# A fused recommender tower: GpSimd's table look-ups spread between its subtractions and run three chunks ahead, stores placed behind the load of the chunk before

## The chip, the cores and the metric

One NeuronCore of one Trainium2 chip runs one program. The metric is the device time in microseconds (us). TensorE is called PE here, VectorE DVE, ScalarE ACT, GpSimd POOL, and SyncE SP; SP issues nearly all plain DMAs.

## The reference

A batch of 512 samples has 32 ids each. Each id picks a row of 16 floats from its own table. Three cross layers of 128 channels follow, all in fp32, then a small MLP:

```python
for i in range(3):
    z = (x0[:, :, None, :] * h[:, None, :, :]).reshape(B, F * G, E)
    y = relu(einsum('oc,bce->boe', Ws[i], z) + bs[i][None, :, None])
    x_keep, h = (y[:, :half], y[:, half:]) if i != 2 else (y, y)
    xs.append(x_keep)
z = sum(concatenate(xs, axis=1), axis=2)
h = concatenate([z, dense_ctx], axis=1)
h = maximum(h @ W_top1 + b_top1, 0.0)
h = maximum(h @ W_top2 + b_top2, 0.0)
y = h @ W_top3
```

Layer 0 multiplies the fields by themselves; layers 1 and 2 multiply the 32 fields by 64 channels of the layer before. So the work is products (elementwise) that a matmul then sums.

## The kernel before

**Chunks and steps.** The batch goes in 16 chunks (`CHUNKS`) of 32 samples, 512 columns of sample times embedding. Step s does layer 1 of chunk s (called `layer` 0 in the code, 8 groups of two tiles), then the first cross layer of chunk s+1 (`layer0`, two groups and a diagonal part), then layer 2 of chunk s-1 (`layer` 1, 8 groups). There are 17 steps. Every engine has its own program, written in this order by hand; semaphores tie them together. Steps in the middle run in a hardware loop of three steps (`over_steps`), the first two and the last few are written out.

**A group.** DVE makes a product of 128x1024 (L473). In groups of kind P (4 of 16), PE takes it as fp32. In the others, ACT rounds it to a high part (L586), the low part is the difference, and PE does three fast fp32r matmuls per tile (L713 to L715). The subtraction is DVE's for kind D (4 groups, L481) and POOL's for kind S (8 groups, four in each layer; L390, `take_low`). There are four buffers each for the rough products, the high parts and the low parts of kind S, one each of kind D. PE takes the groups of layer 1 in the order 1, 0, 3, 2, 4, 7, 5, 6; group 5, the last of kind S, is the last but one.

**ACT's order.** In layer 2, ACT first waits until PE has used all eight groups of layer 1 (`s_used[0]`), drains a bank into `kept` (L555), and only then rounds group 0 of layer 2. Behind its third rounding comes `bring_near` (L594), which waits for `x_still` and the first part of the next chunk's x, and frees DVE's products for `layer0` (L452, L458).

**How x comes in.** POOL computes row numbers (`number_rows`, L374) and issues 8 indirect DMAs (`look_up`, L380) into `emb`, which has three slots (`SLOTS`). SP writes `emb` three times to DRAM (`scratch`, L289, `store_all`), then reads it back in rotated windows into `x_rot` (L302, `load`), which has three slots too: four DMAs of 384 KB for the first 6 tiles (`PART`), four of 640 KB for the rest. `x_still` (L309), 256 KB, is the chunk unrotated, repeated in four blocks of partitions; it has one buffer, which PE reads at the end of `layer0`.

In step s, POOL does four subtractions of layer 1, the 8 look-ups for chunk s+2, then four subtractions of layer 2. Step 0 looks up chunk 3, step 1 nothing, steps 2 to 13 look up chunks 4 to 15. SP takes a chunk at a time: it waits until `layer0` of the chunk before is done, then for the gather, stores, waits for the store, issues `x_still`, and loads both parts.

Of the kernel before, what the change touches and what calls it, by code (L numbers as in the profile page):

```python
# [46 lines left out]
JC = BC // Q  # L47
CHUNKS = B // BC
S0 = [0, 8, 1, 9]
T = F * G // P  # L50
# [4 lines left out]
GT = 2  # L55
NG = T // GT
NG0 = T0 // GT + 1
# [6 lines left out]
OF = {kind: [x for x in ALL if KINDS[x[0]][x[1]] == kind] for kind in "PSD"}  # L64
# [12 lines left out]
SLOTS = 3  # L77
STEPS = CHUNKS + 1
LAST_STEP = STEPS - 1
assert (STEPS - 5) % SLOTS == 0  # L80

PART = 6
PART_0 = 8
# [33 lines left out]
def made(c, layer, g):  # L117

    return NG * c + g + 1
# [21 lines left out]
def dlrm_tower(nc, ids, tables, dense, w0a, w0b, w0d, w_plain, w_split, cin_bias,  # L141
               top1, top1d, top2, bias2, top3, scratch, out):
    with ExitStack() as ctx:
# [6 lines left out]
        def sem(name):  # L150
            return ctx.enter_context(nc.semaphore(name))
# [5 lines left out]
        x_still = sb("x_still", [P, C])  # L157
# [43 lines left out]
        s_rows = sem("s_rows")  # L201
        s_gather = [sem(f"s_gather{k}") for k in range(SLOTS)]
        s_store = sem("s_store")
# [3 lines left out]
        s_x = [[sem(f"s_x{a}{b}") for b in range(2)] for a in range(SLOTS)]  # L207
# [9 lines left out]
        s_made = [sem("s_made1"), sem("s_made2")]  # L217
# [4 lines left out]
        s_used = {-1: sem("s_used0"), 0: sem("s_used1"), 1: sem("s_used2")}  # L222
# [15 lines left out]
        def over_steps(eng, step):  # L238

            for s in range(2):  # L240
                step(s, 0, s, s)
            with eng.Fori(0, (STEPS - 5) // SLOTS) as j:
                for s in range(2, 2 + SLOTS):
                    step(j * SLOTS + s, j + s // SLOTS, s % SLOTS, None)
            for s in range(STEPS - 3, STEPS):
                step(s, s // SLOTS, s % SLOTS, s)

        def bank(c, layer):
# [13 lines left out]
        def stored(c):  # L262

            return 16 * (REPS * (c + 1) - 1)

        def still(c):

            v = scratch[c, 0:F, :]
            return bass.AP(v.tensor, v.offset, [[0, Q], [C, F], [1, C]])
# [6 lines left out]
        @block.sync  # L276
        def _(sp):
            sp.dma_start(ids_sb[:, :], ids).then_inc(s_ids, 16)
            sp.dma_start(w0_sb[:, :, :], w0a).then_inc(s_w0, 16)
            sp.dma_start(w0t_sb[:, :, :], w0b).then_inc(s_w0, 16)  # L280
            sp.dma_start(w0d_sb[SHIFT16, :], w0d).then_inc(s_w0, 16)
            sp.dma_start(cb_sb[:, :], cin_bias).then_inc(s_cb, 16)
            sp.dma_start(w_stage, w_split).then_inc(s_stage, 16)
            sp.dma_start(wp_sb[:, :, :, :], w_plain).then_inc(s_wp, 16)

            def store(c, k, reps=range(REPS), done=s_store):

                for rep in reps:
                    sp.dma_start(scratch[c, F * rep:F * rep + F, :].rearrange("r (q n) -> q r n", q=Q),  # L289
                                 emb[:, k, :, :].rearrange("p j e -> p (j e)")).then_inc(done, 16)  # L290

            def store_all(c, i, k):

                sp.wait_ge(s_gather[k], 16 * JC * (i + 1))
                store(c, k)

                sp.wait_ge(s_store, stored(c))

            def load(c, k, t0, t1, done):

                for q in range(Q):
                    sp.dma_start(x_rot[F * q:F * q + F, k, t0:t1, :],  # L302
                                 windows(c, S0[q] + 2 * t0, t1 - t0)).then_inc(done, 16)

            def fetch(c, i, k, part, prior):

                t0, t1 = ((0, PART), (PART, T))[part]
                if part == 0:
                    sp.dma_start(x_still[:, :], still(c)).then_inc(s_x[k][0], 16)  # L309
                if prior:  # L310

                    sp.wait_ge(s_made[1], made(c - SLOTS, 1, t1 // GT - 1))
                load(c, k, t0, t1, s_x[k][part])


            sp.wait_ge(s_gather[0], 16 * JC)
            store(0, 0, range(2))

            sp.wait_ge(s_store, stored(0))
            sp.dma_start(x_still[:, :], still(0)).then_inc(s_start[0], 16)  # L320
            load(0, 0, 0, GT, s_start[0])
            load(0, 0, GT, T0 + 1, s_start[1])
            load(0, 0, T0 + 1, PART_0, s_x[0][0])
            store(0, 0, range(2, REPS), s_store3)

            sp.wait_ge(s_gather[1], 16 * JC)
            store(1, 1)

            sp.wait_ge(s_store3, 16)
            load(0, 0, PART_0, T, s_x[0][1])  # L330

            sp.wait_ge(s_store, stored(1))

            sp.wait_ge(s_used[-1], NG0)
            fetch(1, 0, 1, 0, False)
            fetch(1, 0, 1, 1, False)
            store_all(2, 0, 2)
            sp.wait_ge(s_used[-1], NG0 * 2)
            fetch(2, 0, 2, 0, False)

            sp.wait_ge(s_wlow, 1)
            fetch(2, 0, 2, 1, False)
            with sp.Fori(1, CHUNKS // SLOTS) as i:
                for k in range(SLOTS):

                    sp.wait_ge(s_used[-1], NG0 * (i * SLOTS + k))
                    store_all(i * SLOTS + k, i, k)
                    fetch(i * SLOTS + k, i, k, 0, True)
                    fetch(i * SLOTS + k, i, k, 1, True)
            for c in range(CHUNKS // SLOTS * SLOTS, CHUNKS):  # L350
                sp.wait_ge(s_used[-1], NG0 * c)
                store_all(c, c // SLOTS, c % SLOTS)
                fetch(c, c // SLOTS, c % SLOTS, 0, True)
                fetch(c, c // SLOTS, c % SLOTS, 1, True)

            sp.wait_ge(s_made[1], NG * (MLP_AFTER + 1))
            for dst, src in ((top1_sb, top1.rearrange("(k p) n -> p k n", p=P)), (top1d_sb, top1d),
                             (top2_sb, top2.rearrange("(k p) n -> p k n", p=P)),
                             (top3_sb[:, :], top3), (b2_sb[:, :], bias2), (dense_sb, dense)):
                sp.dma_start(dst, src).then_inc(s_top, 16)  # L360
            sp.wait_ge(s_ysb, len(LOTS))
            sp.dma_start(out, y_sb).then_inc(s_out, 16)
            sp.wait_ge(s_out, 16)

        @block.gpsimd
        def _(pool):
            def number_rows(c, k, prior=True):

                if prior:

                    pool.wait_ge(s_store, stored(c - SLOTS))
                    if isinstance(c, int):
                        pool.wait_ge(s_store3, 16)
                nc.gpsimd.tensor_tensor(rows_sb[:, k, :], ids_sb[:, bass.ds(c * JC, JC)], base_sb,  # L374
                                        ALU.add).then_inc(s_rows, 1)

            def look_up(k):

                for j in range(JC):
                    nc.gpsimd.indirect_dma_start(  # L380
                        out=emb[:, k, j, :], out_offset=None, in_=tables,
                        in_offset=bass.IndirectOffsetOnAxis(ap=rows_sb[:, k, j:j + 1], axis=0),
                    ).then_inc(s_gather[k], 16)

            def take_low(c, layer, g):

                at = slot("parts S", layer, g)

                pool.wait_ge(s_high[layer], high_done(c, layer, g))
                nc.gpsimd.tensor_tensor(low["S"][:, at, :, :], rough[:, slot("rough S", layer, g), :, :],  # L390
                                        high["S"][:, at, :, :].bitcast(F32), ALU.subtract).then_inc(s_low["S"][layer], 1)

            def step(s, i, k, edge):

                ahead = 3 if edge == 0 else 2 if edge is None else 0
                k2 = (k + ahead) % SLOTS
                if ahead:
                    number_rows(s + ahead, k2)
                if edge != LAST_STEP:
                    s_groups = [g for l, g in OF["S"] if l == 0]  # L400
                    for g in s_groups:
                        if ahead and g == s_groups[-1]:

                            pool.wait_ge(s_rows, s + ahead + 1)
                        take_low(s, 0, g)
                if ahead:
                    look_up(k2)
                if edge != 0:
                    for g in [g for l, g in OF["S"] if l == 1]:
                        take_low(s - 1, 1, g)  # L410

            pool.wait_ge(s_ids, 16)
            for c in range(SLOTS):
                number_rows(c, c, False)

                pool.wait_ge(s_rows, c + 1)
                look_up(c)
            assert STEPS - 4 + 2 == CHUNKS - 1
            over_steps(pool, step)

        @block.vector
# [448 lines left out]
```

## Time and profile before

| | us |
|---|---|
| median of 3 runs (606.78 to 607.64) | 607.19 |
| profiled execution, span | 604.0 |
| PE busy | 511.2 |
| DVE busy | 440.1 |
| POOL busy | 430.8 |
| ACT busy | 288.0 |
| DMA queue of SP, share of 16 engines' span | 64.5% |

The span of the profiled execution is 604.0 us, and 3.2 us of the median lie around it. PE is the busiest engine; the share of busy time alone doesn't say which wait ends last. The steps between `layer0` of chunk 2 (PE at 104.27 us) and `layer0` of chunk 15 (519.87 us) all follow one pattern.

### The profile page before, as it was taken

The numbers are of one execution on the slowest core, as the hardware profiler recorded it, in microseconds if no ns is written. First come the engines' busy times: TensorE is split into PE (matmuls) and PEld (weight loads), VectorE is DVE, ScalarE is ACT, GpSimd is POOL, SyncE is SP. The second block draws the span as 40 slices with busy tenths as digits, with TensorE's granted clock in tenths as the row PEclk, the third lists the DMA queues.
The fourth block names the chain that finished last, engine by engine and source line by source line (L and its number), as shares of the span: only waits on it lengthen the run. The fifth ranks groups of instructions, "written<-read, shape, count | busy, mean of one in ns | idle before, by whom it ended". The sixth has DMA issues, their size and how long they took to land.

```text
span 604.0 us, 5933 instructions
## 1 busy us (share of the span) xinstructions
PE 511.2 (85%) x1674; PEld 315.9 (52%) x1674; DVE 440.1 (73%) x407; ACT 288.0 (48%) x329; POOL 430.8 (71%) x276
## 2 busy tenths in 40 slices
PE   0474836999898897989798889888997989899998
PEld 0223324665555473747374656556474647475656
DVE  2144527979696978989696969696979879794750
ACT  2032204747364644647282827364555647382540
POOL 6765413888878796979698877879697969292460
PEclk9996876999999998999899999999899989999997
DMA  5779585493949596876959394939586786920000
GB/s 184 155 168 200 120 183 113 75 210 76 201 84 206 104 165 139 155 153 120 188 106 201 77 207 87 201 78 195 116 168 134 144 166 128 178 77 0 1 0 0
DMA packets 49538, 79.49 MB, mean 132 GB/s; under 512 B 5043, under 2 KB 13907, under 8 KB 49398
## 3 DMA queue, kind: packets, MB, share of 16 engines
q1 hardware_dynamic: 45430, 78.29, 64.5%
q0 software_dynamic: 4096, 1.06, 1.5%
q8 instruction: 6, 0.10, 0.1%
q14 instruction: 6, 0.05, 0.0%
HBM read 76.18 MB, written 3.15 MB: 131 GB/s over the span
## 4 chain that ended last, share of the span: by engine, by line
POOL 35%; DMA 25%; PE 14%; issue 14%; SPq 7%; DVE 3%; ACT 2%; POOLq 0%; ACTq 0%; DVEq 0%
POOL low_S L390 20%; POOL emb L380 14%; DMA emb<-in_tables,rows_sb 10%; DMA x_rot<-scratch 9%; DMA scratch<-emb 5%; SPq L302 3%; SPq L289 3%; PE side L776 2%; PE y L703 1%; PE y L713 1%; PE y L715 1%; PE y L714 1%; PE side L703 1%; POOL rows_sb L374 1%; PE side L713 1%
## 5 line engine op out<-in xcount | busy, mean ns | idle before, releaser
L390 POOL TENSOR_TENSOR low_S<-rough,high_S 128x1024 fp32r<-128x1024 f32 x128 | 304.0, 2397 | 116.6 <-ACT high_S L586 116.5
L586 ACT ACTIVATE high_S<-rough 128x1024 fp32r<-128x1024 f32 x128 | 135.4, 1058 | 103.7 <-DVE rough L473 102.3
L380 POOL DMA_INDIRECT emb<-in_tables,rows_sb x128 | 121.4, 949 | 36.9 <-issue 35.1
L675 PE MATMUL side<-prod,w_sb 128*128 128x512 f32 x128 | 72.2, 716 | 37.2 <-DVE prod L452 37.2
L473 DVE TENSOR_TENSOR rough<-x_rot,side 128x1024 f32<-128x1024 f32 x64 | 77.6, 1213 | 17.0 <-ACT side L555 9.7
L481 DVE TENSOR_TENSOR low_D<-rough_d,high_D 128x1024 fp32r<-128x1024 f32 x64 | 78.2, 1222 | 12.2 <-ACT high_D L586 11.8
L452 DVE TENSOR_TENSOR prod<-x_rot,side 128x1024 f32<-128x1024 f32 x30 | 35.3, 1218 | 70.6 <-ACT side L594 70.6
L473 DVE TENSOR_TENSOR rough<-x_rot,h 128x1024 f32<-128x1024 f32 x64 | 77.7, 1215 | 1.7 <-ACT h L555 1.3
L586 ACT ACTIVATE high_D<-rough_d 128x1024 fp32r<-128x1024 f32 x64 | 65.7, 1026 | 22.4 <-DVE rough_d L473 16.0
L713 PE MATMUL side<-high_S,w_high 128*128 128x512 f32 x120 | 59.4, 495 | 15.4 <-POOL low_S L390 15.4
L675 PEld LDWEIGHTS side<-prod,w_sb 128*128 128x128 f32 x128 | 27.5, 225 | 75.3 <-DVE prod L452 37.3
L703 PE MATMUL y<-prod,wp_sb 128*128 128x512 f32 x136 | 65.7, 605 | 0.3 <-DVE prod L473 0.3
L703 PE MATMUL side<-prod,wp_sb 128*128 128x512 f32 x120 | 56.9, 597 | 0.0
L594 ACT ACTIVATE side<-x_still 128x512 f32<-128x512 f32 x15 | 9.0, 601 | 98.1 <-DMA x_rot<-scratch 98.1
L713 PE MATMUL y<-high_S,w_high 128*128 128x512 f32 x136 | 54.2, 399 | 0.3 <-POOL low_S L390 0.3
L714 PE MATMUL y<-low_S,w_high 128*128 128x512 f32 x136 | 53.4, 393 | 0.0
L715 PE MATMUL y<-high_S,w_low 128*128 128x512 f32 x136 | 53.3, 392 | 0.0
L713 PE MATMUL y<-high_D,w_high 128*128 128x512 f32 x68 | 33.6, 494 | 18.2 <-DVE low_D L481 18.2
L715 PE MATMUL side<-high_S,w_low 128*128 128x512 f32 x120 | 47.5, 396 | 0.0
L714 PE MATMUL side<-low_S,w_high 128*128 128x512 f32 x120 | 47.3, 394 | 0.0
L703 PEld LDWEIGHTS y<-prod,wp_sb 128*128 128x128 f32 x136 | 24.2, 188 | 31.8 <-issue 29.8
L488 DVE TENSOR_REDUCE feat<-kept 128x512 f32 (+1 forms) x32 | 21.8, 680 | 24.0 <-ACT kept L555 24.0
(66 smaller groups left out, 712.3 us busy)
## 6 DMA issues: line engine op xcount, KB each, us to landing
x_rot<-scratch SPq DMA_DIRECT2D x60, 640.0 KB, 19.2
x_rot<-scratch SPq DMA_DIRECT2D x60, 384.0 KB
x_still<-scratch SPq DMA_DIRECT2D x16, 256.0 KB
scratch<-emb SPq DMA_DIRECT2D x48, 64.0 KB
emb<-in_tables,rows_sb POOLq DMA_INDIRECT x128, 7.9
x_rot<-scratch SPq DMA_DIRECT2D x4, 512.0 KB, 9.0
x_rot<-in_w_split SPq DMA_DIRECT2D x1, 1536.0 KB, 7.0
x_rot<-scratch SPq DMA_DIRECT2D x8, 192.0 KB, 6.3
```

The costliest lines, as they stand in the source:

```text
L380: nc.gpsimd.indirect_dma_start(out=emb[:, k, j, :], out_offset=None, in_=tables, in_offset=bass.IndirectOffsetOnAxis(ap=rows_sb[:, k, j:j ...
L390: nc.gpsimd.tensor_tensor(low["S"][:, at, :, :], rough[:, slot("rough S", layer, g), :, :], high["S"][:, at, :, :].bitcast(F32), ALU.subtr ...
L452: nc.vector.tensor_tensor(prod[:, slot("P", -1, g), :, :], x_rot[:, k, GT * g:GT * g + GT, :], twice(near), ALU.mult).then_inc(s_made0, 1)
L473: nc.vector.tensor_tensor(dst, x_rot[:, (k - layer) % SLOTS, GT * g:GT * g + GT, :], twice(h[layer][:, :]), ALU.mult).then_inc(s_made[laye ...
L481: nc.vector.tensor_tensor(low["D"][:, at, :, :], rough_d[:, :, :], high["D"][:, at, :, :].bitcast(F32), ALU.subtract).then_inc(s_low["D"][ ...
L488: nc.vector.tensor_reduce(feat[:, n, bass.ds(c * BC, BC)], kept[:, n, :].rearrange("p (b e) -> p b e", e=E), AX.X, ALU.add).then_inc(s_fea ...
L586: nc.scalar.activation(high[kind][:, slot(f"parts {kind}", layer, g), :, :], src, ACT.Copy).then_inc(s_high[layer], 1)
L675: mm = nc.tensor.matmul(y[0][:, :], w0_sb[:, GT * g + t, :], prod[:, slot("P", -1, g), t, :], start=g == 0 and t == 0, stop=False)
L703: mm = nc.tensor.matmul(total, wp_sb[:, OF["P"].index((l, g)), t, :], prod[:, slot("P", l, g), t, :], start=start and t == 0, stop=stop an ...
L713: nc.tensor.matmul(total, w_hi, hi, start=start and t == 0, stop=False)
L714: nc.tensor.matmul(total, w_hi, lo, start=False, stop=False)
L715: mm = nc.tensor.matmul(total, w_lo, hi, start=False, stop=stop and t == GT - 1)
```

## The change

Three things change.

1. POOL looks up chunk s+3 in step s, in every step from 0 to 12. The look-ups stand between the subtractions: none behind the first of a step, one behind each of the next six, two behind the eighth. In step 0, which has only four subtractions, it is 2, 3 and 3 behind the second to the fourth.
2. SP, for chunk c: wait for its store; wait until DVE has used the slot's first six tiles; load the first part; wait for `layer0` of chunk c-1; issue `x_still`; wait for the rest of the slot; load the second part. Then it waits for the gather of chunk c+1 and issues its store, without waiting for `layer0`.
3. At the start, `x_still` of chunk 2 stands behind both loads of chunk 2, and the store of chunk 3 behind that. The loop runs over steps 2 to 10; the last six steps are written out.

```diff
-            def fetch(c, i, k, part, prior):
-                t0, t1 = ((0, PART), (PART, T))[part]
-                if part == 0:
-                    sp.dma_start(x_still[:, :], still(c)).then_inc(s_x[k][0], 16)
-                if prior:
-                    sp.wait_ge(s_made[1], made(c - SLOTS, 1, t1 // GT - 1))
-                load(c, k, t0, t1, s_x[k][part])
+            def fetch(c, k):
+                sp.wait_ge(s_store, stored(c))
+                sp.wait_ge(s_made[1], made(c - SLOTS, 1, PART // GT - 1))
+                load(c, k, 0, PART, s_x[k][0])
+                sp.wait_ge(s_used[-1], NG0 * c)
+                sp.dma_start(x_still[:, :], still(c)).then_inc(s_x[k][0], 16)
+                sp.wait_ge(s_made[1], made(c - SLOTS, 1, NG - 1))
+                load(c, k, PART, T, s_x[k][1])
...
-                    sp.wait_ge(s_used[-1], NG0 * (i * SLOTS + k))
-                    store_all(i * SLOTS + k, i, k)
-                    fetch(i * SLOTS + k, i, k, 0, True)
-                    fetch(i * SLOTS + k, i, k, 1, True)
+                    fetch(i * SLOTS + k, k)
+                    store_all(i * SLOTS + k + 1, i + (k + 1) // SLOTS, (k + 1) % SLOTS)
...
+                for n, group in enumerate(groups):
+                    if ahead and n == 1:
+                        pool.wait_ge(s_rows, c + 1)
+                    take_low(*group)
+                    if ahead and n:
+                        look_up(k, range(JC * (n - 1) // (len(groups) - 1), JC * n // (len(groups) - 1)))
```

POOL, in the loop, before: from the last subtraction of layer 1 to the last of layer 2 (`s_high1` and `s_high2` count ACT's roundings of the two layers).

```order
L389 REGISTER_ALU [waits s_rows]
L390 TENSOR_TENSOR low_S<-rough,high_S 128x1024 [waits s_high1]
L380 DMA emb<-in_tables,rows_sb 128x16 x8
L389 ISA
L390 TENSOR_TENSOR low_S<-rough,high_S 128x1024 [waits s_high2]
L389 REGISTER_ALU
L390 TENSOR_TENSOR low_S<-rough,high_S 128x1024 [waits s_high2]
```

The same place in the changed kernel:

```order
L392 REGISTER_ALU
L393 TENSOR_TENSOR low_S<-rough,high_S 128x1024 [waits s_high1]
L383 DMA emb<-in_tables,rows_sb 128x16
L392 ISA
L393 TENSOR_TENSOR low_S<-rough,high_S 128x1024 [waits s_high2]
L383 DMA emb<-in_tables,rows_sb 128x16
L392 REGISTER_ALU
L393 TENSOR_TENSOR low_S<-rough,high_S 128x1024 [waits s_high2]
L383 DMA emb<-in_tables,rows_sb 128x16
```

One look-up now stands between the two layers where eight stood; the other seven stand behind other subtractions.

SP, at the start, before: the store of chunk 2 and its loads (10 tiles are the second part).

```order
L289 DMA scratch<-emb 4x32x128 [waits s_gather2]
L289 DMA scratch<-emb 4x32x128 x2
L309 DMA x_still<-scratch 128x1x512 [waits s_used0,s_store]
L302 DMA x_rot<-scratch 32x6x512 x4
L302 DMA x_rot<-scratch 32x10x512 [waits s_wlow]
L302 DMA x_rot<-scratch 32x10x512 x3
```

The same place in the changed kernel:

```order
L289 DMA scratch<-emb 4x32x128 [waits s_gather2]
L289 DMA scratch<-emb 4x32x128 x2
L300 DMA x_rot<-scratch 32x6x512 [waits s_store]
L300 DMA x_rot<-scratch 32x6x512 x3
L300 DMA x_rot<-scratch 32x10x512 [waits s_wlow]
L300 DMA x_rot<-scratch 32x10x512 x3
L347 DMA x_still<-scratch 128x1x512 [waits s_used0]
L289 DMA scratch<-emb 4x32x128 [waits s_gather0]
L289 DMA scratch<-emb 4x32x128 x2
```

`x_still` of chunk 2 has moved from the front of the batch to its end, and the store of chunk 3 follows it.

## Rows read from the trace of the kernel before

**Rows 1.** The chain that ended last, in order of time: start us, us, what.

```profile
253.69 2.36 POOL low_S L390
...
264.96 6.75 DMA emb<-in_tables,rows_sb
...
273.42 2.85 DMA scratch<-emb
...
278.82 13.26 DMA x_rot<-scratch
...
320.25 0.96 POOL emb L380
```

**Rows 2.** Stretches: length, busy us (instructions) by engine, clock, DMA share, GB/s.

```profile
104.27:132.33 28.06, 28.06 (x99) 18.26 (x98) 22.70 (x21) 17.41 (x20) 22.90 (x13) 1.00 0.67 127
104.27:519.87 415.60, 380.39 (x1275) 238.92 (x1274) 347.10 (x321) 228.66 (x261) 339.33 (x212) 0.98 0.75 144
```

**Rows 3.** Timeline of POOL: start, us, instruction, [idle before <- what ended it].

```profile
256.20 0.96 POOL L380 DMA_INDIRECT emb<-in_tables,rows_sb  x1 [0.15 <-issue]
257.47 0.94 POOL L380 DMA_INDIRECT emb<-in_tables,rows_sb  x1 [0.30 <-issue]
...
264.96 0.94 POOL L380 DMA_INDIRECT emb<-in_tables,rows_sb  x1 [0.30 <-issue]
265.91 2.38 POOL L390 TENSOR_TENSOR low_S<-rough,high_S 128x1024 fp32r<-128x1024 f32 x1
...
277.23 0.20 POOL L374 TENSOR_TENSOR rows_sb<-ids_sb 128x8 int32<-128x8 int32 x1
277.39 9.47 POOL L390 TENSOR_TENSOR low_S<-rough,high_S 128x1024 fp32r<-128x1024 f32 x4
287.01 0.96 POOL L380 DMA_INDIRECT emb<-in_tables,rows_sb  x1 [0.15 <-issue]
```

**Rows 4.** Timelines of PE, ACT and POOL around `layer0` of chunk 2.

```profile
104.27 3.59 PE L675 MATMUL side<-prod,w_sb 128*128 128x512 f32 x8
...
104.46 0.68 ACT L555 ACTIVATE kept<-side,cb_sb 64x512 f32<-64x512 f32 x1 [7.95 <-PE side L715]
105.17 1.06 ACT L586 ACTIVATE high_S<-rough 128x1024 fp32r<-128x1024 f32 x1
...
106.30 2.37 POOL L390 TENSOR_TENSOR low_S<-rough,high_S 128x1024 fp32r<-128x1024 f32 x1 [7.57 <-ACT high_S L586]
```

**Rows 5.** Timeline of PE: twelve fast matmuls lie between these two starts.

```profile
269.07 0.50 PE L713 MATMUL y<-high_D,w_high 128*128 128x512 f32 x1 [1.55 <-DVE low_D L481]
...
271.95 0.39 PE L713 MATMUL y<-high_S,w_high 128*128 128x512 f32 x1
```

**Rows 6.** Timelines of SP and ACT at the load of chunk 2.

```profile
76.02 4.92 SPq L302 DMA_DIRECT2D x_rot<-scratch  x8
...
90.32 0.60 ACT L594 ACTIVATE side<-x_still 128x512 f32<-128x512 f32 x1 [13.65 <-DMA x_rot<-scratch]
```

**Rows 7.** DMA issues of one window each, 78.4:78.9 and 80.5:81: count, KB, us to landing.

```profile
x_rot<-scratch SPq DMA_DIRECT2D x1, 640.0 KB, 13.8
...
x_rot<-scratch SPq DMA_DIRECT2D x1, 640.0 KB, 22.2
```

**Rows 8.** Stretches, columns as in rows 2: the end of that batch, and three stores alone.

```profile
94.00:96.00 2.00, 0.00 (x0) 0.00 (x0) 1.85 (x2) 2.00 (x3) 1.97 (x1) 0.50 1.07 205
...
98.00:100.00 2.00, 2.00 (x5) 1.22 (x4) 2.00 (x2) 0.00 (x0) 0.74 (x1) 0.50 0.30 65
...
68.00:74.00 6.00, 6.00 (x20) 3.41 (x19) 3.08 (x3) 2.37 (x3) 0.62 (x1) 1.00 0.27 61
```

**Rows 9.** Timeline of DVE: products of `layer0`, then of layer 2.

```profile
292.82 2.35 DVE L452 TENSOR_TENSOR prod<-x_rot,side 128x1024 f32<-128x1024 f32 x2 [6.05 <-ACT side L594]
...
298.18 1.22 DVE L473 TENSOR_TENSOR rough_d<-x_rot,h 128x1024 f32<-128x1024 f32 x1
```

**Rows 10.** Timeline of PE: `layer0` of two chunks, a later fast matmul.

```profile
230.12 5.37 PE L675 MATMUL side<-prod,w_sb 128*128 128x512 f32 x8 [3.44 <-DVE prod L452]
...
260.86 3.70 PE L675 MATMUL side<-prod,w_sb 128*128 128x512 f32 x8 [0.60 <-DVE prod L452]
...
528.00 0.50 PE L713 MATMUL y<-high_D,w_high 128*128 128x512 f32 x1 [1.49 <-DVE low_D L481]
```

More of the change, by code:

```diff
@@ L79 @@
 LAST_STEP = STEPS - 1
-assert (STEPS - 5) % SLOTS == 0
+assert (STEPS - 8) % SLOTS == 0
 PART = 6
@@ L241, in over_steps @@
                 step(s, 0, s, s)
-            with eng.Fori(0, (STEPS - 5) // SLOTS) as j:
+            with eng.Fori(0, (STEPS - 8) // SLOTS) as j:
                 for s in range(2, 2 + SLOTS):
                     step(j * SLOTS + s, j + s // SLOTS, s % SLOTS, None)
-            for s in range(STEPS - 3, STEPS):
+            for s in range(STEPS - 6, STEPS):
                 step(s, s // SLOTS, s % SLOTS, s)
@@ L295, in store_all @@
                 store(c, k)
-                sp.wait_ge(s_store, stored(c))
             def load(c, k, t0, t1, done):
@@ L332, in _ @@
             sp.wait_ge(s_store, stored(1))
+            load(1, 1, 0, PART, s_x[1][0])
             sp.wait_ge(s_used[-1], NG0)
-            fetch(1, 0, 1, 0, False)
-            fetch(1, 0, 1, 1, False)
+            sp.dma_start(x_still[:, :], still(1)).then_inc(s_x[1][0], 16)
+            load(1, 1, PART, T, s_x[1][1])
             store_all(2, 0, 2)
+            sp.wait_ge(s_store, stored(2))
+            load(2, 2, 0, PART, s_x[2][0])
+            sp.wait_ge(s_wlow, 1)
+            load(2, 2, PART, T, s_x[2][1])
             sp.wait_ge(s_used[-1], NG0 * 2)
[L339 to L343, printed above, removed]
+            sp.dma_start(x_still[:, :], still(2)).then_inc(s_x[2][0], 16)
+            store_all(3, 1, 0)
+            with sp.Fori(1, (CHUNKS - 1) // SLOTS) as i:
                 for k in range(SLOTS):
-                    sp.wait_ge(s_used[-1], NG0 * (i * SLOTS + k))
-                    store_all(i * SLOTS + k, i, k)
-                    fetch(i * SLOTS + k, i, k, 0, True)
-                    fetch(i * SLOTS + k, i, k, 1, True)
[L350 to L354, printed above, removed]
+                    fetch(i * SLOTS + k, k)
+                    store_all(i * SLOTS + k + 1, i + (k + 1) // SLOTS, (k + 1) % SLOTS)
+            for c in range((CHUNKS - 1) // SLOTS * SLOTS, CHUNKS):
+                fetch(c, c % SLOTS)
+                if c + 1 < CHUNKS:
+                    store_all(c + 1, (c + 1) // SLOTS, (c + 1) % SLOTS)
             sp.wait_ge(s_made[1], NG * (MLP_AFTER + 1))
@@ L375, in number_rows, with look_up @@
                                         ALU.add).then_inc(s_rows, 1)
-            def look_up(k):
-                for j in range(JC):
+            def look_up(k, js):
+                for j in js:
                     nc.gpsimd.indirect_dma_start(
@@ L393, in step @@
             def step(s, i, k, edge):
-                ahead = 3 if edge == 0 else 2 if edge is None else 0
-                k2 = (k + ahead) % SLOTS
+                c, ahead = s + SLOTS, edge is None or edge + SLOTS < CHUNKS
+                groups = [(s, 0, g) for l, g in OF["S"] if l == 0 and edge != LAST_STEP]
+                groups += [(s - 1, 1, g) for l, g in OF["S"] if l == 1 and edge != 0]
                 if ahead:
[L398 to L410, printed above, removed]
+                    number_rows(c, k)
+                for n, group in enumerate(groups):
[4 more added lines that the diff above has]
+                        look_up(k, range(JC * (n - 1) // (len(groups) - 1), JC * n // (len(groups) - 1)))
             pool.wait_ge(s_ids, 16)
@@ L416, in _ @@
                 pool.wait_ge(s_rows, c + 1)
-                look_up(c)
-            assert STEPS - 4 + 2 == CHUNKS - 1
+                look_up(c, range(JC))
             over_steps(pool, step)
```

## The prediction, made before the changed kernel had run

> **What bounds the kernel now.** I read the chain that ended last first [rows 1]. Between the start and the last steps it repeats a ring over two steps: a subtraction of layer 1 ends, the eight look-ups start at 256.20 us, the last one lands 6.75 us behind its start at 264.96, the stores land at 276.27, the first part of the load lands at 292.08, DVE's products follow, and the look-ups of two steps later start at 320.25. That is 64.05 us for two steps. Second, the stretches [rows 2]: `layer0` of chunk 2 starts at 104.27 and that of chunk 15 at 519.87, 13 steps in 415.6 us, 31.97 us each. One of these steps (104.27 to 132.33) PE went through without a gap: 28.06 us is what PE needs. So each step has 3.9 us that are not PE's work, and the ring through look-ups, store and load holds them.
>
> **Loads leave the ring.** In the changed kernel a gather is issued a step earlier, and the first part of a load may start when DVE has done the third product of layer 2, which is 298.18 + 1.22 - 292.82 = 6.6 us behind the start of the `layer0` products of the chunk before [rows 9]. It lands within some 14 us (13.26 from the last of the four issues, rows 1), 21 us behind those products, and is wanted about 32 behind them. `x_still` follows `layer0` and the first part, ahead of the second. So I cost the loads in the steps at nothing; the cover is 11 us. If it were gone, a step would cost what it costs now. The wait on `x_still` stands ahead of the second part and of the next store in SP's queue. The store of chunk c+1 needs the last of the spread look-ups (some 17 us behind `layer0`, from the ring below), 6.75 us to land and 4.6 for issue and store (271.71 to 276.27): 28.6 us, against about 37 at which the load that needs it may start. Covered too.
>
> **What is late next: POOL's new order.** POOL's own prices [rows 3]: four subtractions in 9.47 us, 2.37 each; a look-up behind a subtraction costs 0.15 + 0.96 = 1.11, a second one directly behind it 1.24; the row numbers 0.16. A step of the changed kernel is 8 x 2.37 + 6 x 1.11 + 2.35 + 0.16 = 28.1 us of work, as much as PE's. But POOL can't run on without a stop. ACT rounds the first group of layer 2 only after PE has used all groups of layer 1 and the bank is drained. From the end of these groups on PE (where `layer0` begins when nothing is missing) to POOL's subtraction it is 106.30 - 104.27 = 2.03 us [rows 4]. And PE can't finish layer 1 before POOL has subtracted its last group, which is the last but one on PE: 12 fast matmuls from then, 271.95 - 269.07 = 2.88 us [rows 5], and 0.04 for the hand-over. From the end of POOL's last subtraction of layer 1 to its first of layer 2 there are therefore at least 0.04 + 2.88 + 2.03 = 4.95 us.
>
> Today the eight look-ups stand exactly there: 256.20 to 265.90 with 0.15 ahead, 9.85 us, and the subtraction follows with no wait [rows 3]. They hide that gap. Spread out, one look-up stands there, and the other seven stretch the rest of POOL's round, which now closes over a single step:
>
> - 8 subtractions: 18.96
> - 5 single look-ups, between groups of layer 2 and of the next layer 1: 5.55
> - the pair behind the last group: 2.35
> - row numbers: 0.16
> - the gap, with one look-up inside: 4.95
>
> The round is 31.97 us. By coincidence it is the step of today to the hundredth. Without a wait anywhere else it can't be shorter; the spread of the prices (2.25 to 2.42 for a subtraction) makes it 31.6 to 32.4. DVE is busy 347.10 / 13 = 26.7 us in a step, ACT 17.6 [rows 2], so neither sets it.
>
> **The steps.** Look-ups end with step 12, so `layer0` of chunks 3 to 13 comes in 11 rounds of 31.97 = 351.7 us. The next round lacks two look-ups, 31.97 - 2.22 = 29.75, the last one all: PE's own 28.06. Sum 409.5 instead of 415.6: -6.1 us.
>
> **The start.** `x_still` of chunk 2 is now the last of the batch. Today ACT's copy waits until 90.32 us for the first part and `x_still` [rows 6]. The eight loads are issued in 4.92 us from 76.02, so the last at about 80.5. In order of issue their second parts land 13.8 to 22.2 us behind their issue, the last at 102.7 [rows 7]. DMA activity shows why: it is full until about 98, then about a quarter of the engines (share 0.30) works on to 102; the same quarter (0.27) carries three stores alone [rows 8]. `x_still` has the same form as a store, four blocks, and rides with that quarter. Moved to the end it can't shorten the queue, so it lands at about 102.7 instead of before 90.3. ACT stands in front of that copy; behind it are the hand-over of layer 1 of chunk 0, the `kept` drains and the roundings that POOL and PE wait for. Everything after shifts by +12.4 us. Bounds: 0 (it lands with the first part as today) and 14 (its own 256 KB added to the tail). I take 12.4, since the bytes ahead of it are the same.
>
> The Trainium skill has this on the page "DMA: Bandwidth & Descriptors", section "Why a DMA increments its semaphore by 16 and not by 1": a copy is split over the largest number of engines up to 16 that divides the slowest dimension of both sides, which gives 4 for this one. The share of 0.27 above agrees.
>
> **The end.** From `layer0` of chunk 15 on there are no look-ups and no loads: 604.0 - 519.87 = 84.1 us. One wait of 1.49 us at 528.00, due to DVE having come late through the load [rows 10], falls away: -1.5.
>
> **Sum.** +12.4 - 6.1 - 1.5 = +4.8 us: a span of 608.8. The profiled execution's 604.0 stands 3.2 below the median of 607.19, so the time is 612.0 us.
>
> **Rivals.**
>
> *`x_still` isn't last* (0.12). The loads of 640 KB do end in order of issue, but that shows nothing on a DMA of a different form behind them. If its quarter of the engines served it early, the 12.4 us fall away: 599.6, faster than before. The same page, section "Queues, rings and completion order", says that completion is not in order of issue across DMAs of one engine; by that rule, `x_still` could be complete at the old time, and the total would be this rival's. The landing times above do not bear it out.
>
> *POOL's gap closes* (0.08). If ACT could round the first group of layer 2 earlier than the chain above says, POOL would run at its 28.1 us of work: 11 x (31.97 - 28.1) = 42.6 us less, 569. Against it: POOL waited 7.57 us at 106.30 with nothing else to do, and ACT's rounding came 0.71 behind the drain.
>
> *PE's clock falls* (0.07, slower still). PE would idle 3.9 us in a step, in two or three pieces. After an idle time of 3.44 us the four products of `layer0` took 5.37 us, after 0.60 only 3.70 [rows 10]; 1.49 us at 528.00 left the next matmul at full pace. If pieces of about 1.9 us lower it, a step costs up to 1.67 more: 11 x 1.67 = 18.4, 630.
>
> *The loads stay on the ring* (0.05): the change doesn't free them, for instance because `x_still` waits behind the first part on its quarter of the engines. Then the 13 steps cost 415.6 as today, and only the start moves: 607.19 + 12.4 = 619.6.
>
> *The round is shorter by 0.3 to 0.5 us* (0.10): 12.0 - 4.4, about 607.6, no change that can be told.
>
> **How the numbers follow.** The forecast has 0.58. Its own range is 607.5 to 617, from 31.6 to 32.4 a round. A measurement of this kernel can tell 0.2%, 606.0 to 608.4, from no change. Faster: 0.12 and 0.08, and 0.03 of the shorter round: 0.23. Same: 0.07 of the shorter round and 0.05 of the forecast: 0.12. Slower: 0.65. The range 599 to 620 takes in the first rival and the one at 619.6 and leaves out those at 569 and 630, 0.15, and with the forecast's own tails some 0.2.
>
> **What would show it.** ACT's copy of chunk 2 at about 102.7 instead of 90.32; if it stands near 90, the first rival holds. POOL idle 3.5 to 4 us once in a step, ahead of the first subtraction of layer 2, ended by ACT's rounding, and not ahead of others. PE waiting in layer 1 for POOL's low parts, which it hardly does today. ACT's copy no longer waiting for DMAs in the steps. `layer0` of successive chunks 31.6 to 32.4 apart; 28 to 29 apart would say that my gap is wrong, and an uneven pattern that the loads still matter.

## Result, and the profile after

The changed kernel takes 609.88 us (median of 5 runs, 609.86 to 611.94), the kernel before in the same runs 606.78 (606.26 to 607.64): a ratio of 1.0059, with a 95% interval of 1.0042 to 1.0076. It is slower by 0.6%, and the whole interval lies beyond the 0.2% that the prediction named as what can be told. The forecast was 612.0, its range 599 to 620.

The page of the changed kernel: span, busy times, the chain that ended last by engine and by line, and two groups of instructions (busy us, mean ns | idle before, releaser).

```profile
span 608.9 us, 5779 instructions
PE 509.2 (84%) x1674; PEld 310.2 (51%) x1674; DVE 442.6 (73%) x407; ACT 285.7 (47%) x329; POOL 433.1 (71%) x276
POOL 48%; PE 21%; issue 17%; DMA 8%; SPq 5%; ACT 1%; POOLq 0%; DVE 0%; ACTq 0%
L393 POOL TENSOR_TENSOR low_S<-rough,high_S 128x1024 fp32r<-128x1024 f32 x128 | 304.8, 2390 | 132.5 <-ACT high_S L584 131.2
L383 POOL DMA_INDIRECT emb<-in_tables,rows_sb x128 | 125.3, 979 | 26.0 <-issue 23.3
```

Busy times have hardly changed, but the chain has. In the kernel before, the ring held a gather, a store and a load in every two steps [rows 1]. Now DMA's 8% stand only in the start. Behind it, in most rounds, the chain stays on POOL and counts a wait of 3.8 us in each as "issue". In the rounds at 439 and 471 us it follows what POOL waits for: from POOL's last subtraction of layer 1 to PE, to ACT and back to POOL (start us, us, what).

```profile
465.21 2.40 POOL low_S L393
...
467.64 0.50 PE side L711
...
471.41 1.07 ACT high_S L584
...
472.54 2.37 POOL low_S L393
```

From the end of the one subtraction (467.61) to the start of the other it is 4.93 us.

The timeline of POOL through one round, the answer to [rows 3]:

```profile
271.76 2.38 POOL L393 TENSOR_TENSOR low_S<-rough,high_S 128x1024 fp32r<-128x1024 f32 x1
274.30 0.96 POOL L383 DMA_INDIRECT emb<-in_tables,rows_sb  x1 [0.16 <-issue]
279.10 2.38 POOL L393 TENSOR_TENSOR low_S<-rough,high_S 128x1024 fp32r<-128x1024 f32 x1 [3.84 <-ACT high_S L584]
281.61 0.96 POOL L383 DMA_INDIRECT emb<-in_tables,rows_sb  x1
282.59 2.40 POOL L393 TENSOR_TENSOR low_S<-rough,high_S 128x1024 fp32r<-128x1024 f32 x1
```

Between the end of the last subtraction of layer 1 (271.76 + 2.38 = 274.14) and the first of layer 2 (279.10) lie 4.96 us, with one look-up in them and a wait of 3.84. No other subtraction of the round waits. From 150 to 473 us this wait is 3.83 or 3.84 us in every round.

PE in the same round: the end of layer 1 and `layer0`.

```profile
264.81 0.50 PE L711 MATMUL side<-high_S,w_high 128*128 128x512 f32 x1 [1.54 <-POOL low_S L393]
...
270.68 0.50 PE L711 MATMUL side<-high_S,w_high 128*128 128x512 f32 x1 [1.46 <-POOL low_S L393]
...
274.20 0.50 PE L711 MATMUL side<-high_S,w_high 128*128 128x512 f32 x1
...
277.06 3.59 PE L673 MATMUL side<-prod,w_sb 128*128 128x512 f32 x8
```

PE now waits twice in layer 1 for POOL's low parts, 3.0 us in all. From group 5 on (274.20) it goes without a stop to `layer0`, 2.86 us later. ACT there:

```profile
269.03 0.60 ACT L592 ACTIVATE side<-x_still 128x512 f32<-128x512 f32 x1
277.25 0.68 ACT L553 ACTIVATE kept<-side,cb_sb 64x512 f32<-64x512 f32 x1 [7.62 <-PE side L713]
277.96 1.06 ACT L584 ACTIVATE high_S<-rough 128x1024 fp32r<-128x1024 f32 x1
```

The copy of `x_still` doesn't wait any more. The drain stands ahead of the rounding, and ACT stood idle for 7.62 us ahead of it, until PE had ended layer 1: POOL waits for PE, by way of ACT, and PE has waited for POOL.

The stretches between `layer0` of chunks 2 and 13 and from that of chunk 15 to the end (columns of [rows 2]):

```profile
115.88:470.50 354.62, 319.91 (x1079) 197.48 (x1078) 300.02 (x275) 190.78 (x220) 295.83 (x187) 1.00 0.72 147
529.11:608.90 79.79, 77.00 (x277) 47.57 (x275) 48.80 (x47) 36.63 (x44) 37.88 (x16) 0.99 0.05 15
```

Eleven rounds take 354.62 us, 32.24 each, at a granted clock of 1.00. The last step and the MLP take 79.79 instead of 84.13 us.

The start, ACT's copy for chunk 2, the answer to [rows 6]; and the piece of the chain that ends there:

```profile
101.65 0.60 ACT L592 ACTIVATE side<-x_still 128x512 f32<-128x512 f32 x1 [21.43 <-DMA x_still<-scratch]
```

```profile
80.81 20.82 DMA x_still<-scratch
```

It starts 11.3 us later than before, and `layer0` of chunk 2 11.6 later (115.88 against 104.27).

### The profile page after: what moved, and what is told of

It reads as the page before. It is cut to its first block, busy times and chain, and to the rows that moved or that the text cites. A ratio compares the mean times of both kernels' runs of the same rounds, so it can differ in the third digit from the quotient of the medians.

```text
span 608.9 us, 5779 instructions
## 1 busy us (share of the span) xinstructions
PE 509.2 (84%) x1674; PEld 310.2 (51%) x1674; DVE 442.6 (73%) x407; ACT 285.7 (47%) x329; POOL 433.1 (71%) x276
## 4 chain that ended last, share of the span: by engine, by line
POOL 48%; PE 21%; issue 17%; DMA 8%; SPq 5%; ACT 1%; POOLq 0%; DVE 0%; ACTq 0%
POOL low_S L393 30%; POOL emb L383 17%; DMA x_still<-scratch 3%; SPq L300 3%; DMA scratch<-emb 3%; PE y L701 2%; PE side L711 2%; PE side L701 2%; PE y L713 2%; SPq L289 2%; PE y L711 2%; PE y L712 2%; PE side L713 2%; PE side L712 2%; PE side L774 1%
## 5 line engine op out<-in xcount | busy, mean ns | idle before, releaser
L383 POOL DMA_INDIRECT emb<-in_tables,rows_sb x128 | 125.3, 979 | 26.0 <-issue 23.3
L479 DVE TENSOR_TENSOR low_D<-rough_d,high_D 128x1024 fp32r<-128x1024 f32 x64 | 78.4, 1225 | 55.2 <-ACT high_D L584 54.9
L711 PE MATMUL side<-high_S,w_high 128*128 128x512 f32 x120 | 54.0, 450 | 59.6 <-POOL low_S L393 58.1
L553 ACT ACTIVATE kept<-side,cb_sb 64x512 f32<-64x512 f32 x31 | 21.2, 683 | 110.7 <-PE side L713 110.3
L673 PE MATMUL side<-prod,w_sb 128*128 128x512 f32 x128 | 63.5, 642 | 10.5 <-DVE prod L450 10.5
L711 PEld LDWEIGHTS side<-high_S,w_high 128*128 128x128 f32 x120 | 22.7, 189 | 89.6 <-POOL low_S L393 85.3
L711 PE MATMUL y<-high_S,w_high 128*128 128x512 f32 x136 | 55.8, 410 | 0.4 <-POOL low_S L393 0.4
L711 PE MATMUL y<-high_D,w_high 128*128 128x512 f32 x68 | 40.2, 592 | 7.7 <-DVE low_D L479 7.7
L673 PEld LDWEIGHTS side<-prod,w_sb 128*128 128x128 f32 x128 | 25.9, 205 | 39.6 <-issue 32.3
L701 PEld LDWEIGHTS y<-prod,wp_sb 128*128 128x128 f32 x136 | 24.2, 188 | 31.8 <-issue 30.6
## 6 DMA issues: line engine op xcount, KB each, us to landing
x_rot<-scratch SPq DMA_DIRECT2D x60, 640.0 KB, 12.4
```

The costliest lines, as they stand in the source:

```text
L383: nc.gpsimd.indirect_dma_start(out=emb[:, k, j, :], out_offset=None, in_=tables, in_offset=bass.IndirectOffsetOnAxis(ap=rows_sb[:, k, j:j ...
L479: nc.vector.tensor_tensor(low["D"][:, at, :, :], rough_d[:, :, :], high["D"][:, at, :, :].bitcast(F32), ALU.subtract).then_inc(s_low["D"][ ...
L553: return nc.scalar.activation(dst, bank(c, layer)[part, :], ACT.Relu, bias=cb_sb[part, layer:layer + 1])
L673: mm = nc.tensor.matmul(y[0][:, :], w0_sb[:, GT * g + t, :], prod[:, slot("P", -1, g), t, :], start=g == 0 and t == 0, stop=False)
L701: mm = nc.tensor.matmul(total, wp_sb[:, OF["P"].index((l, g)), t, :], prod[:, slot("P", l, g), t, :], start=start and t == 0, stop=stop an ...
L711: nc.tensor.matmul(total, w_hi, hi, start=start and t == 0, stop=False)
```

## The experiments

Theory A: the eight look-ups between the layers were cover for the gap PE to ACT to POOL. Spread out, they leave it open (3.84 us) and lengthen the rest of POOL's round. Its rivals: B, PE or DVE or the loads hold the steps at about 32 us wherever the look-ups stand; C, only the start costs time. Every edit stands against the changed kernel unless said otherwise. Ratios are against the kernel before, with a 95% interval; its median was 606.9 us beside the first five kernels and 606.49 beside the last three. A step is the distance of DVE's `x_still` products of two chunks.

**1. The look-ups together again, still three ahead (e1_lump).** All eight of a step stand behind the fourth subtraction.

```diff
-                    if ahead and n:
-                        look_up(k, range(JC * (n - 1) // (len(groups) - 1), JC * n // (len(groups) - 1)))
+                    behind = (0, 0, 0, 8, 0, 0, 0, 0) if len(groups) == 8 else (0, 0, 0, JC)
+                    if ahead and n < len(behind) and behind[n]:
+                        look_up(k, range(sum(behind[:n]), sum(behind[:n + 1])))
```

> The changed kernel with one part undone: all eight look-ups stand behind the fourth subtraction of a step (the last of layer 1), as before the change, but still three chunks ahead and with SP's new order. Theory A (the spread look-ups open POOL's gap): POOL does not wait ahead of the first subtraction of layer 2, a round is 18.96 + 0.16 + 9.85 = 29.0 us instead of 32.24 if nothing else sets in, so 609.9 - 11 x 3.3 - 2.4 = about 571; up to 583 if SP's own chain of store, load and x_still, which has had 11 us to spare in 32, is what comes next. Theory B (SP's new order or the earlier gathers hold the round at 32, the spread is harmless): 605 to 613.

577.68 us, ratio 0.9519 (0.9489 to 0.9549). POOL's timeline, between the layers:

```profile
232.65 0.94 POOL L383 DMA_INDIRECT emb<-in_tables,rows_sb  x1 [0.30 <-issue]
233.62 9.45 POOL L393 TENSOR_TENSOR low_S<-rough,high_S 128x1024 fp32r<-128x1024 f32 x4
```

Four subtractions follow without a wait, and the early steps are 28.7 to 29.0 us. A stands, B falls: the place of the look-ups alone costs 32 us. From about 310 us on the steps are 29.3 to 30.2, though, and ACT's copy waits for `x_still`, 0.64 us at first and up to 4.01:

```profile
459.49 0.60 ACT L593 ACTIVATE side<-x_still 128x512 f32<-128x512 f32 x1 [4.01 <-DMA x_still<-scratch]
```

The timeline of SP shows what is new there:

```profile
444.06 1.83 SPq L300 DMA_DIRECT2D x_rot<-scratch  x4
445.99 0.62 SPq L311 DMA_DIRECT2D x_still<-scratch  x1
446.87 1.83 SPq L300 DMA_DIRECT2D x_rot<-scratch  x4
448.98 15.66 SPq L289 DMA_DIRECT2D scratch<-emb  x3
473.51 1.79 SPq L300 DMA_DIRECT2D x_rot<-scratch  x4
```

The issue of three stores takes 15.66 us behind the eight loads, and the last store lands only at 473.5; the next load is then issued at once. So SP's own sequence of load, store and landing sets when the next load starts. From one first load to the next it takes 29.5 to 30.6 us throughout the run, a little more than the early steps; only when the lead of the loads is used up do the steps slow down. A piece of the chain of waits there:

```profile
460.00 13.50 DMA scratch<-emb
```

In the changed kernel the same issue takes about 2 us:

```profile
269.69 2.07 SPq L289 DMA_DIRECT2D scratch<-emb  x3
```

**2. `x_still` of chunk 2 ahead of the second part (e2_xstill_first).**

```diff
-            sp.wait_ge(s_wlow, 1)
-            load(2, 2, PART, T, s_x[2][1])
             sp.wait_ge(s_used[-1], NG0 * 2)
             sp.dma_start(x_still[:, :], still(2)).then_inc(s_x[2][0], 16)
+            sp.wait_ge(s_wlow, 1)
+            load(2, 2, PART, T, s_x[2][1])
```

> The changed kernel with x_still of chunk 2 issued ahead of that chunk's second part instead of behind it; nothing else. Theory A (ACT's copy waits for the end of the queue): the copy goes from 101.65 back to about 90 us and the whole run with it, 609.9 - 11.4 = 598.5. Theory B (the second part or a later wait would hold the start anyway): 607 or more.

600.74 us, ratio 0.9887 (0.9858 to 0.9916), 9.1 below the changed kernel. The steps are still 32.2. ACT's copy:

```profile
91.90 0.60 ACT L592 ACTIVATE side<-x_still 128x512 f32<-128x512 f32 x1 [13.97 <-DMA x_still<-scratch]
```

The copy is 9.75 us earlier, and so is the end. So 9.75 of the start's 11.3 us are the place of one DMA in the batch. The expected 598.5 is missed by 2.2 us: the copy comes at 91.90 instead of about 90, as `x_still` still stands behind the first four loads and lands last of what the copy waits for.

**3. Both (e3_both).** Edits 1 and 2.

> Both edits at once: look-ups in one block behind the last subtraction of layer 1, three ahead, and x_still of chunk 2 ahead of the second part. Theory A: the two gains add, 559 to 572. Theory B: 596 to 613.

569.43 us, ratio 0.9361 (0.9318 to 0.9404). The two gains, 32.2 and 9.1, come to 41.3, and 40.4 were measured, the same within the spread of the runs (566.16 to 570.86 here): they are two separate costs, neither of which hides the other.

**4. Layer 1's drain behind the first rounding of layer 2 (e4_keep_later).** The gap attacked from ACT's side, with the look-ups spread.

```diff
-            KEEP1_AFTER = 0
+            KEEP1_AFTER = 1
```

> The changed kernel with one constant of ACT's order changed: in layer 2, ACT rounds the first group before it waits for PE's end of layer 1 and drains that bank, not behind it (KEEP1_AFTER from 0 to 1). POOL's look-ups stay spread. Theory A (the gap ahead of POOL's first subtraction of layer 2 is ACT's wait for PE): the wait of 3.84 us there shrinks to 0, but the third group's rounding still stands behind the drain, so that some 1.5 to 2 us of waiting come back one subtraction later; round 30.0 to 30.6, 609.9 - 11 x 1.9 = 585 to 592. Theory B (the gap is only slack of POOL in a round that something else sets): no change, 607 to 613.

596.6 us, ratio 0.9806 (0.9761 to 0.985), a smaller gain than the expected 585 to 592; steps of 30.9, not 30.0 to 30.6. POOL:

```profile
267.66 2.38 POOL L393 TENSOR_TENSOR low_S<-rough,high_S 128x1024 fp32r<-128x1024 f32 x1 [0.36 <-ACT high_S L584]
270.19 0.96 POOL L383 DMA_INDIRECT emb<-in_tables,rows_sb  x1 [0.15 <-issue]
273.16 2.36 POOL L393 TENSOR_TENSOR low_S<-rough,high_S 128x1024 fp32r<-128x1024 f32 x1 [2.01 <-ACT high_S L584]
```

The wait ahead of the first subtraction shrank from 3.84 to 0.36, but the second now waits 2.01. ACT's rounding for it stands behind the drain and a product of DVE:

```profile
269.29 0.68 ACT L553 ACTIVATE kept<-side,cb_sb 64x512 f32<-64x512 f32 x1 [1.71 <-PE side L713]
270.00 1.02 ACT L584 ACTIVATE high_D<-rough_d 128x1024 fp32r<-128x1024 f32 x1
272.02 1.06 ACT L584 ACTIVATE high_S<-rough 128x1024 fp32r<-128x1024 f32 x1 [1.00 <-DVE rough L471]
```

With 0.21 ahead of the third, 2.58 of the 3.84 us of waiting are still there, one group later, and the step fell by the other 1.3. So the gap lies in ACT's order as well as in POOL's, and the greater part of it can't be had by this edit. The profiled execution also lost 3.4 us behind `layer0` of chunk 15 (83.2 us against 79.8), where the granted clock fell (more on this under "The end" below).

**5. The spread alone (e5_spread_alone).** The kernel before, look-ups two chunks ahead and SP's old order, with only the places of the look-ups changed.

```diff
-                        take_low(s, 0, g)
-                if ahead:
-                    look_up(k2)
-                if edge != 0:
-                    for g in [g for l, g in OF["S"] if l == 1]:
-                        take_low(s - 1, 1, g)
+                    take_low(*group)
+                    if ahead and n:
+                        look_up(k2, range(JC * (n - 1) // (len(groups) - 1), JC * n // (len(groups) - 1)))
```

> The kernel before the change with the look-ups spread behind the subtractions, still two chunks ahead and with SP's old order. Theory A (look-ups sit on the ring through gather, store and load, which the change opens by going three ahead): the last look-up now leaves POOL at the end of the step, some 17 us later than before, the ring closes over one step instead of two, and a step takes 45 to 50 us: 770 to 820 in all. Theory B (spreading costs nothing by itself): 600 to 615.

742.29 us in a single run, steps of about 43.5 us: a large loss, as expected, but smaller than the 770 to 820 forecast. The chain of waits says why:

```profile
326.75 2.24 DMA emb<-in_tables,rows_sb
...
330.73 2.78 DMA scratch<-emb
...
335.86 13.25 DMA x_rot<-scratch
```

The ring of gather, store and load is back and now starts behind the last subtraction of a step. But the last look-up lands in 2.24 us, not 6.75 [rows 1]: the DMA share is 0.05 around it (326 to 329 us), and was 0.77 to 1.09 in the kernel before (262 to 268). So the spread costs 135 us by itself (742.29 against 606.9), and the third chunk ahead with SP's new order gives 132 of them back (742.29 against 609.88). Which of these two does it wasn't tested.

**6. Two look-ups more in the gap (e6_dose).** The counts of edit 1 are 0, 0, 0, 3, 1, 1, 1, 2.

> The changed kernel with two of the spread look-ups moved into POOL's gap: three behind the fourth subtraction instead of one, none behind the second and third. Nothing else. Theory A (each look-up in the gap is free, each elsewhere costs 1.12 us a round): 32.24 - 2 x 1.12 = 30.0 a round, POOL's wait shrinks from 3.84 to about 1.6, 585; if a second ring (hand-over of layer0, then POOL) sets in, a round of 30.6 and 591. Theory B (only one block of eight, or none, helps, because look-ups interleaved with subtractions cost more by themselves): 600 to 610.

592.82 us, ratio 0.9774 (0.9757 to 0.9791), steps of 30.7. POOL, then PE:

```profile
260.80 4.74 POOL L393 TENSOR_TENSOR low_S<-rough,high_S 128x1024 fp32r<-128x1024 f32 x2
...
268.21 0.94 POOL L383 DMA_INDIRECT emb<-in_tables,rows_sb  x1 [0.31 <-issue]
271.29 2.37 POOL L393 TENSOR_TENSOR low_S<-rough,high_S 128x1024 fp32r<-128x1024 f32 x1 [2.13 <-ACT high_S L585]
```

```profile
263.25 0.50 PE L712 MATMUL side<-high_S,w_high 128*128 128x512 f32 x1 [0.31 <-POOL low_S L393]
```

Two look-ups taken from other places are 2 x 1.12 = 2.2 us, if the gap keeps its 4.96; the step got 1.5 shorter, as expected for a second ring (30.6 and 591). PE waits last for the third subtraction (at 263.25). The fourth ends at 265.54 and is ready before PE comes to it, so PE's own work closes the ring, and the gap behind the fourth has grown to 5.75 us. The dose works in the right direction, up to a second ring.

**7. The next store ahead of the second part (e7_store_mid).** Edit 3, and `fetch` is cut in two:

```diff
+            def fetch_rest(c, k):
                 sp.wait_ge(s_made[1], made(c - SLOTS, 1, NG - 1))
                 load(c, k, PART, T, s_x[k][1])
...
                     fetch(i * SLOTS + k, k)
                     store_all(i * SLOTS + k + 1, i + (k + 1) // SLOTS, (k + 1) % SLOTS)
+                    fetch_rest(i * SLOTS + k, k)
```

> As e3_both, with the store of chunk c+1 issued between x_still and the second part of chunk c instead of behind the second part. Theory A (in e1 and e3 the rounds grew from 28.9 to about 30 us because the stores queue behind 2.5 MB of loads and the next load waits for them): all rounds stay at 28.9 to 29.0, about 10 us less than e3 in its later rounds, 559 to 564. Theory B (the DMA engines are full, the order of their work is no matter): 567 to 572.

565.07 us, ratio 0.9321 (0.9305 to 0.9337), a little above the expected 559 to 564, and 4.4 below edit 3 instead of about 10. SP:

```profile
434.95 2.05 SPq L289 DMA_DIRECT2D scratch<-emb  x3
```

The stores' issue takes 2.05 us again, and the steps are 28.9 to 29.0 up to the last (28.1), behind two at the start of 30.5 and 28.7; ACT's copy doesn't wait in any of them. This shows that the stores' long issue in edit 1 was due to the loads ahead of them, and that it made the uneven steps.

**8. A spread that leaves the gap filled (e8_fit_gap).** Edit 7 with the counts 0, 1, 1, 4, 1, 1, 0, 0: four look-ups in the gap, four elsewhere.

> As e7_store_mid, with half of the look-ups in the gap and the rest spread: behind the eight subtractions of a step stand 0, 1, 1, 4, 1, 1, 0, 0. Theory A (a gap of 4.95 us takes four look-ups, 4.85 us; the others cost the same wherever they stand): POOL's round is its work alone, 28.3 to 28.6, so 5 to 7 us less than e7, 552 to 558. Theory B (look-ups between subtractions delay the low parts that PE takes next): no less than e7, 560 or more.

558.47 us, ratio 0.9219 (0.9192 to 0.9245), 0.5 above the expected 552 to 558; steps of 28.7, just above the 28.3 to 28.6 expected. POOL across the gap, and the stretches:

```profile
249.39 0.95 POOL L388 DMA_INDIRECT emb<-in_tables,rows_sb  x1 [0.31 <-issue]
250.41 2.37 POOL L398 TENSOR_TENSOR low_S<-rough,high_S 128x1024 fp32r<-128x1024 f32 x1
```

```profile
114.00:475.00 361.00, 359.33 (x1242) 229.59 (x1241) 342.20 (x315) 219.56 (x251) 328.43 (x201) 1.00 0.78 165
```

POOL doesn't wait, and PE is busy for 359.33 of 361.00 us. Spreading four of the look-ups does no harm; emptying the gap does. Not all of the 6.6 us below edit 7 are due to this: in the profiled executions `layer0` of chunk 15 comes 3.8 us earlier (476.75 against 480.53), and another 3.2 us are gained after it, where the granted clock fell in edit 7 and not here. This version beats both kernels, by 7.8% and 8.4%.

## Why the prediction was right or wrong

**What bounds the steps: right.** The loads left the ring, and POOL's round with the open gap took their place. The gap was forecast at 4.95 us and is 4.96, POOL idles 3.84 in it once in a round, behind ACT's rounding, and PE waits twice in layer 1. Experiments 1, 4, 6 and 8 move the gap and the steps follow.

**The size of a round: 31.97 forecast, 32.24 measured.** The term that was too small is the work around the gap. The subtraction was taken at 2.37 us, the price of four in a row [rows 3]. Between look-ups they run up to 2.43, 2.390 in the mean of all 128. In the round from 279.10 us the eight take 19.10 us (18.96 forecast), the five single look-ups with their idle time 5.63 (5.55), the pair 2.40 (2.35), and the gap is 0.01 longer: 0.28 together. Eleven rounds: +3.0 us. The lower bound of 31.6 didn't follow from its own prices: eight subtractions at 2.25 would have made it 31.0.

**The next-to-last round: 29.75 forecast, 30.54 measured.** Taking away the two look-ups' 2.22 us brought the round only 1.70 down from 32.24. It is near the 30.7 at which experiment 6 met its second ring; whether it is the same one wasn't followed up. The last one was 28.07, as forecast (28.06). +0.8 us.

**The start: +12.4 forecast, +11.3 at ACT's copy, +11.6 at `layer0`.** `x_still` landed last of the batch, 1 to 2 us behind the last load. That it rides on a quarter of the engines was read from shares; experiment 2 shows only that its place in the batch decides. In the changed kernel the share is 1.01 from 96 to 98 us and 0.26 to 0.34 from 98 until `x_still` lands, which fits. The window of 0.27 [rows 8] didn't hold three stores alone, as the prediction has it: 0.37 MB moved in it, and the stores are 192 KB. The term was good to 0.8 us. The Trainium skill's rule that completion isn't in order of issue across DMAs of one issuing engine (page "DMA: Bandwidth & Descriptors", section "Queues, rings and completion order") spoke for the rival at 599.6. It allows another order and doesn't demand one: here `x_still` was issued last and landed last, 20.82 us behind its issue.

**The end: −1.5 forecast, −4.3 measured.** The wait of 1.49 us went. The rest was missed: in the profiled execution of the kernel before, the small matmuls of the MLP ran at a granted clock of 0.50 (597 to 604 us), the lower of the two levels, 1.2 GHz; in that of the changed kernel it was 1.00 (602.5 to 606.5 us). It had fallen from 1.00 behind a stretch in which PE was busy throughout (588 to 595 us). Their timeline, before and after:

```profile
595.25 1.73 PE L766 MATMUL side<-feat,x_rot 128*128 128x64 f32 x8
...
597.45 3.67 PE L776 MATMUL side<-x_rot 128*128 128x64 f32 x16 [0.47 <-ACT x_rot L662]
```

```profile
602.73 1.00 PE L764 MATMUL side<-feat,x_rot 128*128 128x64 f32 x8
604.20 2.00 PE L774 MATMUL side<-x_rot 128*128 128x64 f32 x16 [0.47 <-ACT x_rot L660]
```

That is 2.4 of the 2.8 us missed. Nothing in the edit touches them. In experiments 3, 4, 5 and 7 the granted clock falls again there, in 1, 2, 6 and 8 it doesn't, so it is no property of the change. One execution of each kernel was profiled; whether the fall goes with the kernel or with the execution stays open.

**From the profiled span to the median: 3.2 us forecast, 0.98 measured** (609.88 - 608.9). Each execution of the changed kernel took 1.8 to 2.7 us more than its own span. The rest is which execution was profiled: the spans of the five lie between 607.2 and 610.1.

**The sum.** A span of 608.8 was forecast and 608.9 measured, because the terms' errors cancel: −0.8 (start), +3.0 (rounds), +0.8 (next-to-last), −2.8 (end). That the span was hit so closely is luck. The sign isn't: measured, the start costs 11.6, the thirteen steps give back 2.4 (413.2 instead of 415.6) and the end 4.3, +4.9 in all. The median is 2.1 below the forecast, by the step from span to median.

**The rivals.** *`x_still` isn't last*: it was. *POOL's gap closes*: it did not by itself; experiment 4 shows what it takes, and with the gap filled by look-ups the time was 577.68, not the 569 us named for this rival; 569.43 took the mended start as well. *PE's clock falls*: two waits of 1.5 us left it at 1.00 throughout the rounds. *The loads stay on the ring*: ACT's copy never waits for them in the steps. *A shorter round*: it was longer.

What the prediction did not see is how much lay beside it. It named the spread as the cause of the new bound, but took the change as one piece. With the third chunk ahead and SP's new order, but the look-ups left together, the kernel gained 5% (experiment 1).

## What to carry to other kernels

A block of work on an in-order engine that seems to stand in the way may be filling a wait that the other engines impose on it. Before spreading it, measure the wait that follows where it goes and leave in place as much as covers it, here four look-ups of eight. A DMA that the next step needs first goes ahead of the bulk loads in the queue, and a queue with large loads in it holds up whatever its engine issues behind them, here by 8 to 14 us.

## What the runs showed of the hardware that was not expected

- **Issuing can block.** In the steps, three stores of 64 KB took SP 2.05 to 2.14 us to issue when they stood ahead of the loads' second part (experiment 7) or came later than the loads (the changed kernel), and 9.82 to 16.22 right behind all eight loads in experiment 1. At the start of the changed kernel, right behind eight loads and `x_still`, they took 14.45. In experiment 7 the loads' own issue was long instead, 18.11 to 18.91 us for eight, and the steps stayed at 28.9 to 29.0:

```profile
437.26 18.83 SPq L300 DMA_DIRECT2D x_rot<-scratch  x8
```

- **A gather's landing depends on what else runs:** in the chains that ended last it took 6.75 to 8.03 us in the steps of the kernel before, beside a load, and 2.24 to 2.40 in experiment 5, where the DMA share around one of them was 0.05.
- **A look-up's idle time depends on what stands ahead of it:** 0.15 or 0.16 us behind a subtraction, 0.30 or 0.31 behind another look-up, in the timelines read here.
- **The clock at the very end differs between profiled executions** with the same last instructions: sixteen matmuls of 64 columns took 3.67 us in the kernel before (granted clock 0.50) and 2.00 in the changed one (1.00).
